# Group norm and linear attention: the first image's statistics in four batches instead of two, with its projections placed between them

### Which function is being tuned?

```python
def reference(x, Wq, bq, Wk, bk, Wv, bv, gamma):
    n = group_norm(x, groups=32, eps=1e-5)      # over 16 channels x 4096 pixels, no affine part
    xf = n.reshape(16, 512, 4096)
    q = einsum('bcn,dc->bdn', xf, Wq) + bq      # d = 64
    k = einsum('bcn,dc->bdn', xf, Wk) + bk
    v = einsum('bcn,oc->bon', xf, Wv) + bv
    vk  = einsum('bcn,bdn->bcd', v, k)          # no softmax
    out = einsum('bcd,bdn->bcn', vk, q)
    return x + (gamma * out + n)
```

### What was edited?

For image 0 the statistics have the bounds 0, 4, 8, 12, 16 in place of 0, 10, 16; the other images keep theirs. On TensorE the first half's projections of image 0 are taken out of the loop over images and stand ahead of it, four after each batch from the second on, and the transposes of Wv stand between the third and the last four of them; the bias product follows the last projection instead of preceding the last two. On GpSimd the four batches' deviations and folds follow each other, on ScalarE the four batches' copies and then the four copies of WvT. The remaining edits pass the image number to the helpers and count batches per image.

```diff
+    BOUNDS0 = (0, 4, 8, 12, G)
...
@@ GpSimd
             pool.wait_ge(s_wc, 1 + 1)
-            deviations(0, 0)
-            fold(0, 0)
+            for b in range(batches(0)):
+                deviations(0, b)
+                fold(0, b)
...
-                if not tail:
+                if not first and not tail:
                     deviations(p, 1)
                     fold(p, 1)
...
@@ ScalarE
             last.then_inc(s_wc, 1)
-            mean_taken(0, 0)
-            variance_taken(0, 0)
+            for b in range(batches(0)):
+                mean_taken(0, b)
+                variance_taken(0, b)
+            for c in range(CC):
+                act.wait_ge(s_wt, 2 + c)
+                nc.scalar.activation(WvT[:, c, :], ps_ring[:, c % 2, :], ACT.Copy).then_inc(s_wc, 1)
...
-                if first:
-                    for c in range(CC):
-                        act.wait_ge(s_wt, 2 + c)
-                        nc.scalar.activation(WvT[:, c, :], ps_ring[:, c % 2, :], ACT.Copy).then_inc(s_wc, 1)
...
@@ TensorE
             pe.wait_ge(s_built, 3)
+
             mean_product(0, 0)
             variance_product(0, 0)
+            mean_product(0, 1)
+            variance_product(0, 1)
+            for g in range(0, 4):
+                project(0, 0, g)
+            mean_product(0, 2)
+            variance_product(0, 2)
+            for g in range(4, 8):
+                project(0, 0, g)
+            mean_product(0, 3)
+            variance_product(0, 3)
+            for g in range(8, 12):
+                project(0, 0, g)
+            for c in range(CC):
+                transpose_wv(c)
+            channel_product(0)
+            for g in range(12, G):
+                project(0, 0, g)
+            bias_product(0)
             for p in range(IMAGES + 1):
                 first, tail = p == 0, p == IMAGES
-                if not tail:
+                between = not first and not tail
+                if between:
                     project(p, 0, 0)
...
-                        if first:
-                            transpose_wv(v)
                         sum_pair(p, 0, 2 * v)
                         sum_pair(p, 0, 2 * v + 1)
```

More of the change, by code:

```diff
@@ L38, in bass_groupnorm_linear_attention @@
     BOUNDS = (0, 10, G)
-    BATCHES = len(BOUNDS) - 1
+    BOUNDS0 = (0, 4, 8, 12, G)
     EPS = 1e-5
@@ L171, in misc_uses @@
                 MISC[name] = len(MISC)
-        misc_uses(("mean", 0, 0), ("var", 0, 0))
+        for b in range(len(BOUNDS0) - 1):
+            misc_uses(("mean", 0, b), ("var", 0, b))
         for p in range(IMAGES):
-            misc_uses(("mean", p, 1), ("var", p, 1), ("chan", p), ("bias", p), ("ksum", p))
+            if p > 0:
+                misc_uses(("mean", p, 1), ("var", p, 1))
+            misc_uses(("chan", p), ("bias", p), ("ksum", p))
             misc_uses(("kT", p, 0, 0), ("kT", p, 0, 1), ("kT", p, 1, 0))
@@ L194, in fill_no, with bounds, batches, batch @@
             return half_no(p, h) * FILLS + f
[L196 to L200, removed]
+        def bounds(p):
+            return BOUNDS if p else BOUNDS0
+        def batches(p):
+            return len(bounds(p)) - 1
+        def batch(p, b):
+            return slice(bounds(p)[b], bounds(p)[b + 1])
+        def width(p, b):
+            return bounds(p)[b + 1] - bounds(p)[b]
+        def batch_no(p, b):
+            return b if p == 0 else batches(0) + (p - 1) * batches(1) + b
         def out_banks(p, g):
@@ L303, in deviations @@
             def deviations(p, b):
[L305 to L309, removed]
+                done = 6 * batch_no(p, b)
+                means = bn[:, batch(p, b), :, 1::3]
+                spreads = bn[:, batch(p, b), :, 2::3]
+                neg = neg_mean[p % 2][:, batch(p, b)].unsqueeze(2).broadcast_to([P, width(p, b), PIECES])
+                d, d2, e = dev[:, batch(p, b), :], dev2[:, batch(p, b), :], e2[:, batch(p, b), :]
                 def by_half(a):
                     return a.rearrange("p g (h k) -> p g h k", h=HALVES)
-                pool.wait_ge(s_msum, p * BATCHES + b + 1)
+                pool.wait_ge(s_msum, batch_no(p, b) + 1)
                 nc.gpsimd.tensor_scalar(by_half(e), spreads, 2.0 / TN, 1.0, ALU.mult, ALU.mult).then_inc(s_dev, 1)
@@ L324, in deviations @@
                 pool.wait_ge(s_dev, done + 5)
-                nc.gpsimd.tensor_tensor(ehalf[:, batch(b), :], e2[:, batch(b), 0:2], e2[:, batch(b), 2:4], ALU.add)\
+                nc.gpsimd.tensor_tensor(ehalf[:, batch(p, b), :], e2[:, batch(p, b), 0:2], e2[:, batch(p, b), 2:4], ALU.add)\
                     .then_inc(s_dev, 1)
                 pool.wait_ge(s_dev, done + 6)
-                nc.gpsimd.tensor_tensor(esum[:, batch(b)], ehalf[:, batch(b), 0], ehalf[:, batch(b), 1], ALU.add)\
+                nc.gpsimd.tensor_tensor(esum[:, batch(p, b)], ehalf[:, batch(p, b), 0], ehalf[:, batch(p, b), 1], ALU.add)\
                     .then_inc(s_e2, 1)
             def fold(p, b):
-                a = scale_a[p % 2][:, batch(b)]
+                a = scale_a[p % 2][:, batch(p, b)]
                 pool.wait_ge(s_taken, MISC["var", p, b] + 1)
-                nc.gpsimd.tensor_tensor(a, gvar[:, batch(b)], minus_half[:, batch(b)], ALU.pow).then_inc(s_pow, 1)
-                pool.wait_ge(s_pow, p * BATCHES + b + 1)
+                nc.gpsimd.tensor_tensor(a, gvar[:, batch(p, b)], minus_half[:, batch(p, b)], ALU.pow).then_inc(s_pow, 1)
+                pool.wait_ge(s_pow, batch_no(p, b) + 1)
                 if b == 0:
                     at_least(pool, s_proj, R * half_no(p, 0))
-                for g in range(BOUNDS[b], BOUNDS[b + 1]):
+                for g in range(bounds(p)[b], bounds(p)[b + 1]):
                     nc.gpsimd.tensor_scalar(W_fold[:, g, :], W_four[:, g, :], scale_a[p % 2][:, g:g + 1], 1.0,
                                             ALU.mult, ALU.mult).then_inc(s_fold, 1)
-                nc.gpsimd.tensor_tensor(beta[p % 2][:, batch(b)], a, neg_mean[p % 2][:, batch(b)], ALU.mult)
-                nc.gpsimd.tensor_scalar(scale_a1[p % 2][:, batch(b)], a, 1.0, 1.0, ALU.mult, ALU.add)\
+                nc.gpsimd.tensor_tensor(beta[p % 2][:, batch(p, b)], a, neg_mean[p % 2][:, batch(p, b)], ALU.mult)
+                nc.gpsimd.tensor_scalar(scale_a1[p % 2][:, batch(p, b)], a, 1.0, 1.0, ALU.mult, ALU.add)\
                     .then_inc(s_table, 1)
@@ L358, in residual @@
                     pool.wait_ge(s_tr, pair_no(p + 1, 0, 0))
-                    pool.wait_ge(s_table, (p + 1) * BATCHES)
+                    pool.wait_ge(s_table, batch_no(p + 1, 0))
                 xs = X[p % 2][:, g, :]
@@ L385, in _ @@
                         residual(p - 1, g)
-                if not tail:
+                if not first and not tail:
                     deviations(p, 1)
                     fold(p, 1)
-                    pool.wait_ge(s_table, (p + 1) * BATCHES)
+                if not tail:
+                    pool.wait_ge(s_table, batch_no(p + 1, 0))
                     scaled_deviations(p)
@@ L415, in mean_taken @@
                 act.wait_ge(s_misc, MISC["mean", p, b] + 1)
-                nc.scalar.activation(neg_mean[p % 2][:, batch(b)], ps_misc[:, 0:width(b)], ACT.Copy, scale=-1.0)\
+                nc.scalar.activation(neg_mean[p % 2][:, batch(p, b)], ps_misc[:, 0:width(p, b)], ACT.Copy, scale=-1.0)\
                     .then_inc(s_taken, 1)
@@ L420, in variance_taken @@
                 act.wait_ge(s_misc, MISC["var", p, b] + 1)
-                nc.scalar.activation(gvar[:, batch(b)], ps_misc[:, 0:width(b)], ACT.Copy, bias=EPS).then_inc(s_taken, 1)
+                nc.scalar.activation(gvar[:, batch(p, b)], ps_misc[:, 0:width(p, b)], ACT.Copy, bias=EPS).then_inc(s_taken, 1)
             def by_channel(table, k):
@@ L427, in shifts_taken @@
             def shifts_taken(p):
-                act.wait_ge(s_table, (p + 1) * BATCHES)
+                act.wait_ge(s_table, batch_no(p + 1, 0))
                 at_least(act, s_kb, p * CC)
@@ L624, in mean_product @@
                 misc_free(("mean", p, b))
-                pe.wait_ge(s_msum, p * BATCHES + b + 1)
-                nc.tensor.matmul(ps_misc[:, 0:width(b)], group_mean[:, :], msum[:, batch(b)], start=True, stop=True)\
+                pe.wait_ge(s_msum, batch_no(p, b) + 1)
+                nc.tensor.matmul(ps_misc[:, 0:width(p, b)], group_mean[:, :], msum[:, batch(p, b)], start=True, stop=True)\
                     .then_inc(s_misc, 1)
@@ L630, in variance_product @@
                 misc_free(("var", p, b))
-                pe.wait_ge(s_e2, p * BATCHES + b + 1)
-                nc.tensor.matmul(ps_misc[:, 0:width(b)], group_mean[:, :], esum[:, batch(b)], start=True, stop=True)\
+                pe.wait_ge(s_e2, batch_no(p, b) + 1)
+                nc.tensor.matmul(ps_misc[:, 0:width(p, b)], group_mean[:, :], esum[:, batch(p, b)], start=True, stop=True)\
                     .then_inc(s_misc, 1)
@@ L837, in statistics @@
```

(10 more changed lines are left out.)

### Where does the old version spend its time?

One profiled execution on the slowest core, in us unless ns is written; L12 is line 12 of the kernel. 1 busy time (PEld: TensorE's weight loads), 2 busy tenths in 40 slices (PEclk: granted clock), 3 DMA queues, 4 the chain that ended last, 5 costly groups with the idle time before them and its releaser, 6 DMA issues.

```text
span 1242.2 us, 26562 instructions
## 1 busy us (share of the span) xinstructions
PE 1147.5 (92%) x10260; PEld 406.3 (33%) x10260; DVE 929.8 (75%) x1139; ACT 291.5 (23%) x579; POOL 647.7 (52%) x1002
## 2 busy tenths in 40 slices
PE   0799999999999999999999999999999999999995
PEld 0333333333333333333332333333233333333331
DVE  6377786968779597786968778596876868778556
ACT  3222222222222222212222221222212222222220
POOL 1407455572736637375563745557275562845634
PEclk9999999999999999999999999999999999999998
DMA  9814758777675886768687685877668677675447
GB/s 281 262 52 155 248 177 267 240 220 223 218 250 189 263 252 212 223 204 261 204 256 230 217 248 181 262 238 228 200 201 252 206 251 221 222 242 177 132 116 271
DMA packets 99565, 271.83 MB, mean 219 GB/s; under 512 B 33136, under 2 KB 33136, under 8 KB 99440
## 3 DMA queue, kind: packets, MB, share of 16 engines
q1 hardware_dynamic: 50288, 135.86, 36.2%
q10 hardware_dynamic: 49152, 134.28, 33.8%
HBM read 135.79 MB, written 134.22 MB: 217 GB/s over the span
## 4 chain that ended last, share of the span: by engine, by line
PE 62%; DVE 17%; ACTq 6%; issue 6%; ACT 4%; POOL 3%; DVEq 0%; POOLq 0%
PE ps_p L664 31%; PE ps_ring L732 14%; PE ps_S L690 8%; DVE xT L856 8%; ACTq L243 5%; DVE X L892 5%; DVE bn L843 4%; POOL X L368 2%; PE ps_S L715 2%; PE ps_misc L675 2%; ACT k_rows L472 2%; PE ps_ring L701 1%; PE ps_misc L644 1%; ACTq L240 1%; ACT k_rows L501 1%
## 5 line engine op out<-in xcount | busy, mean ns | idle before, releaser
L664 PE MATMUL ps_p<-X,W_fold 32*128 32x512 f32 x4096 | 500.3, 611 | 4.0 <-POOL W_fold L340 4.0
L892 DVE TENSOR_TENSOR X<-ps_ring,X 128x1024 f32<-128x1024 f32 x201 | 245.1, 1219 | 207.5 <-PE ps_ring L732 207.5
L843 DVE BATCH_NORM_STATS2 bn<-X 128x6 f32<-128x512 f32 x512 | 317.8, 675 | 8.8 <-DMA X<-in_x_dram 8.3
L361 POOL TENSOR_SCALAR X<-X,scale_a,beta 128x1024 f32<-128x1024 f32 x256 | 302.8, 1198 | 13.7 <-issue 13.7
L856 DVE STREAM_TRANSPOSE xT<-X 128x1024 f32<-128x1024 f32 x256 | 303.6, 1219 | 8.3 <-PE ps_S L690 8.1
L732 PE MATMUL ps_ring<-q_rows,VK 64*32 64x512 f32 x3936 | 268.4, 602 | 10.4 <-DVE X L892 6.4
L664 PEld LDWEIGHTS ps_p<-X,W_fold 32*128 32x128 f32 x4096 | 190.9, 185 | 258.3 <-issue 233.3
L690 PE MATMUL ps_S<-xT,kT 128*64 128x512 f32 x1024 | 261.0, 613 | 2.9 <-DVE xT L856 0.7
L368 POOL TENSOR_TENSOR X<-k_rows,X 128x1024 f32<-128x1024 f32 x45 | 106.2, 2361 | 229.7 <-ACT k_rows L501 229.7
L334 POOL TENSOR_TENSOR scale_a<-gvar,minus_half 128x10 f32<-128x10 f32 (+1 forms) x32 | 52.8, 1650 | 114.2 <-ACT gvar L421 114.2
L690 PEld LDWEIGHTS ps_S<-xT,kT 128*64 128x64 f32 x1024 | 57.0, 136 | 152.0 <-issue 83.5
(11 more groups left out here) (73 smaller groups left out, 463.9 us busy)
## 6 DMA issues: line engine op xcount, KB each, us to landing
X<-in_x_dram SPq DMA_DIRECT2D x992, 128.0 KB, 3.3
out_dram<-X ACTq DMA_DIRECT2D x992, 128.0 KB, 3.5
X<-in_x_dram ACTq DMA_DIRECT2D x32, 128.0 KB, 9.0
out_dram<-X SPq DMA_DIRECT2D x32, 128.0 KB, 3.6
X<-in_L_conv_Wv_dram SPq DMA_DIRECT2D x1, 1024.0 KB, 10.2
bv_all<-in_L_conv_bv_dram SPq DMA_DIRECT2D x1, 256.0 KB, 7.2
X<-in_L_conv_Wq_dram SPq DMA_DIRECT2D x1, 128.0 KB, 3.1
X<-in_L_conv_Wk_dram SPq DMA_DIRECT2D x1, 128.0 KB, 4.3
```

The source lines that it names most:

```text
L361: nc.gpsimd.tensor_scalar(xs, xs, scale_a1[p % 2][:, g:g + 1], beta[p % 2][:, g:g + 1], ALU.mult, ALU.add).then_inc(s_res, 1)
L664: mm = nc.tensor.matmul(ps_p[:, r, :], W_fold[r * Q:(r + 1) * Q, g, :], X[p % 2][r * Q:(r + 1) * Q, g, h * TN:(h + 1) * TN], start=(g == 0 ...
L843: last = nc.vector.bn_stats(bn[:, g, h, :], X[p % 2][:, g, h * TN:(h + 1) * TN])
L892: nc.vector.tensor_tensor(y, out_banks(p, g), y, ALU.add).then_inc(s_done, 1)
```

### How long did it take before?

| what | value |
|---|---|
| time, median of 3 runs | 1245.43 us (1243.42 to 1248.35) |
| the profiled execution's own time | 1244.02 us |
| its span in the profile | 1242.2 us |
| TensorE (PE) busy | 1147.5 us, 92% |
| VectorE (DVE) busy | 929.8 us, 75% |
| GpSimd (POOL) busy | 647.7 us, 52% |
| ScalarE (ACT) busy | 291.5 us, 23% |
| first projection of image 0 begins | 34.28 us |
| first copy of k begins | 55.87 us |
| second half's projections of image 0 begin | 59.06 us |

### What was predicted before the run?

Bound: image 0's start-up ladder of small dependent GpSimd, TensorE and ScalarE steps. Start +2.6, gaps +1, transposes +2.5, bias +1.9 put k about 7.7 us later; less about 2.4, net about +5.5: 1251.0 us (1247.5 to 1255.0).

### Did it help?

Slower: a run takes 0.78% more time than it did.

The changed kernel takes 1254.72 us (median of 6 runs, 1250.97 to 1261.09) against 1245.68 us (6 runs, 1243.39 to 1248.35): the ratio is 1.0078 with a 95% interval of 1.005 to 1.0107, so it is slower by 6 to 13 us.

A forecast was written before the change was run, and what follows sets the result against it.

The forecast's parts named there:

- within 0.5%: Whole kernel: the outcome of a time within 0.5% of the kernel before, chance 0.51, against slower 0.45 and faster 0.04.
- the sum: Image 0: start +2.6, gaps about +1, transposes +2.5, bias +1.9, k near 63.5 us; about 2.4 back, net about +5.5.
- the gaps: Before batches 2 and 3, between projections: about 2.5 us each, TensorE mostly idle; about +1 us net against the former gaps.
- no earlier start: Start of image 0: ScalarE takes the first mean only after its copy into W_four, so four batches start no earlier.
- the ladder ahead of the first projection: Image 0 start: small dependent GpSimd, TensorE and ScalarE steps put the first projection near 36.9 instead of 34.28 us.
- the transposes of Wv: Ahead of image 0's last four projections: +2.5 us before k, about 2.4 us given back in the second half.
- the slow start: Image 0's first projections: run slowly at the same granted clock, a stretch of some 6 us that stays.
- The net of +5.5 us: Whole change: about 5.5 us later after the second half's give-back, absorbed by nothing later as TensorE runs 92% busy.
- the bias: Behind image 0's last projection: the copy of k also waits about 1.9 us for bias product and ScalarE's bias steps.

### Why was the prediction right in direction and wrong in size?

The prediction put the kernel at 1251.0 us (1247.5 to 1255.0), with "within 0.5%" likeliest. It measured 1254.72 us, near the upper end of that range, and slower by 0.78%, so the likeliest outcome did not come. The step that failed is the sum: it had no term for TensorE's clock, which cost 3.2 to 3.5 us, and it put the net of the gaps at 1 us where it was about 3. The reasons, one by one:

**The main cause.** The change put each later batch's mean and variance as a pair into TensorE's in-order stream, the second batch's ahead of the first projection and the others between projections, so TensorE stood idle while ScalarE and GpSimd did the steps between the two, and its clock fell to half behind some such spells, and behind the wait for ScalarE at the copy of k. Both parts were taken away singly. With the order alone spread, so that the steps run under projections, the mark (ScalarE's copy of the first image's finished sum of keys and pixels) came 4.18 us earlier; with the order kept and matmuls that nobody reads put in the idle spells, the clock stayed at 1.00 and it came 3.47 us earlier; with both it was 95.66 us, against 95.31 before and 102.79 in the changed kernel. That is 7.13 of 7.48 us, of which I put 1.2 us down to chance, since the first projections ran at half pace for 3.7 us in that execution and for 6.1 in the one of the kernel before. So order and clock are most of the loss, and some 1.5 us of it are not assigned.

**Right: no earlier start.** The prediction said that ScalarE's copy into W_four still gates the first mean. It does: the copy ends at 28.71 us and the mean follows at 28.73.

**Right: the ladder ahead of the first projection.** Four projections wait for two batches instead of one; 36.9 us was forecast for the first, 36.98 measured. The power on four columns was put at about 1.0 us and took 1.02.

**Right in length, wrong in the net: the gaps.** About 2.5 us with TensorE mostly idle were named for each later batch. From the mean's product to the next projection they were 2.5 and 2.6 us (42.35 to 44.83, 48.47 to 51.05), of which 1.80 us each idle. But their net against the former gaps was put at about +1 us and was about +3: in the kernel before, the second batch's two products took 0.3 us each between projections, and TensorE waited 0.23 and 1.09 us there, about 2 us in all against 5.1.

**Right, as a wash: the transposes of Wv.** They were said to cost 2.5 us ahead of k and to give back 2.4 in the second half. With the transposes alone put back into the second half the mark went from 102.79 to 104.39 us, 1.0 us of it by a slower pace of the first 32 matmuls, and the ratio stayed at 1.0078: their place is no visible part of the loss.

**Wrong: no term for the clock.** The prediction's sum priced every projection behind the first few us at full pace, although it had the slow start in its rows, read there as slow "at the same granted clock". It reckoned k at 63.5 us, 7.7 later, though its terms (2.6, 1, 2.5 and 1.9) add up to 8.0; k came at 64.38, and the 32 matmuls at 51.05 us alone took 1.52 us more than their like at 44.83 (5.23 against 3.71). Again after k, 32 matmuls at 67.56 us took 5.41, which is 1.70 us more. Both sit in stretches with the granted clock at 0.50 that follow idle spells; with these spells filled the mark came 3.47 us earlier. The Trainium skill, in "TensorE: Matmul & The Clock Gate", section "HAM oscillation — how this bites in real kernels", tells of a kernel in which waits of about 3 to 5 us for data between bursts of matmuls send the clock back to half rate, so that the next burst starts cold. The trace agrees in kind, with 0.50 at 51 to 53 and at 69 to 71 us, but the idle spells just before were shorter here, 1.80 and 2.02 us. The net of +5.5 us at the mark was short by 2.0: the clock added 3.2 to 3.5 us and the gaps 2 more than forecast, the bias took 1.1 less, and the slow stretch at the very start, counted as unchanged, took about 1.2 less; smaller gains of about 1 us are left. In the kernel before the first weight loads came about 0.85 us apart from 34.28 until 40.38 us, in the changed one from 36.98 until 40.54. The shorter stretch is not shown to come from the change: with the kernel before's two batches and the same start, 34.33 us, the loads came at twice the pace from 38.55 us on.

**Also mis-sized: the bias.** The prediction added 1.9 us for the bias product and ScalarE's bias steps. The product itself, 1.05 us on TensorE, is in both kernels before k and only moved; what is new is ScalarE's part behind it, 0.92 us from the end of the product (63.46) to the copy of k (64.38), where before the copy began 0.14 us behind the last projection's end (55.73). So the term was about 0.8 us.

**Open.** The medians differ by 9.0 us, the mark by 7.5. The interval of the ratio (6 to 13 us) holds 7.5. The profiled execution lost another 9.3 us in the later images, where the code is the same; six variants of the changed kernel showed no such loss there. Some later images take 75 to 77.5 us instead of 73.4, in the kernel before too. The longest, two in the changed kernel's profile (77.5 and 77.0 us) and one in the kernel before's (77.5), each hold a stretch of 3.4 us at granted clock 0.50, at 685.6, 989.4 and 897.1 us; what else lengthens them stays open.

### What carries over to other kernels?

A finer batch at the start moves nothing forward where the gate of the first batch stays, as ScalarE's copy into W_four did here; look first at what releases the first step. In an in-order engine do not place two products with a round trip through other engines between them as neighbours: put the other work between them. And price an idle spell of TensorE twice, once as idle time and once as matmuls at half clock that may follow it; work that bridges a spell may be worth more there than elsewhere: a variant with projections between mean and variance, the bias product back at its old place and the transposes of Wv taken out of the spell they had bridged had a wait of 4.18 us and 20.5 us at half clock.

### What did the runs show of the hardware that was not expected?

- The clock can stay at half through busy work: in the variant with four batches, projections between mean and variance, and the transposes of Wv in the second half it was 20.5 us at 0.50 behind a wait of 4.18 us, while TensorE was busy for 16.84 of the 21 us around it.
- An idle spell of 1.80 us in the changed kernel was followed by full pace once (44.83 us, 3.71 for 32 matmuls) and by half clock once (51.05 us, 5.23); in the variant with the transposes of Wv put back into the second half it was the other way round (5.41 at 45.36, 3.71 at 53.17). The length of the spell alone did not tell.
- The granted clock reads 1.00 where the first projections run slowly: in the kernel before 28 matmuls from 35 to 40 us, against 42 from 60 to 65, at the same reading. That 1.00 is not recorded: the clock record of this trace begins at 40.34 us and that of the changed kernel at 40.51, just where the loads of weights become faster (40.38 and 40.54). Ahead of it the loads are as long and as far apart as under a granted clock of 0.50, so the pace there is that of the half clock. The first line is of the kernel before, the second of the changed one at 0.50:

```profile
39.57 0.35 PEld L664 LDWEIGHTS ps_p<-X,W_fold 32*128 32x128 f32 x4 [0.50 <-issue]
...
52.92 0.35 PEld L679 LDWEIGHTS ps_p<-X,W_fold 32*128 32x128 f32 x4 [0.50 <-issue]
```
